# Count matrix of a graph network built in half strips, partly between the sums that read it

### Which function is being tuned?

```python
def step(h, w):
    m = h @ w
    agg = jax.ops.segment_sum(m[src], dst, num_segments=n_nodes)
    gi = agg @ gru_wih.T + gru_bih
    gh = h @ gru_whh.T + gru_bhh
    ...
    r = jax.nn.sigmoid(ir + hr)
    z = jax.nn.sigmoid(iz + hz)
    n = jnp.tanh(i_n + r * h_n)
    return ((1.0 - z) * n + z * h, None)
h, _ = jax.lax.scan(step, h, conv_w)          # 5 steps
...
def layer(h, W, b):                           # 2 mean layers
    s = jax.ops.segment_sum(h[edge_src], edge_dst, num_segments=n)
    return jax.nn.relu((h + s / denom) @ W + b)
```

### What does the change do?

Batches have 8 windows instead of 10, and the unit of the build is a half strip (11 of them, 134 batches). The first half strip is built ahead of layer 0, with the message rows of layer 0 among its batches; each later one is built while TensorE multiplies the half strip before it, its batches being placed between the chunks (`PE_SHARE`, `DVE_SHARE`). Layer 0 reads its counts from `ring`, where they are made, and they are stored to HBM for the later layers. The batches use the PSUM banks of the gates (`psG`), so each waits for the other's readers. GpSimd no longer waits for the build before it gathers. Parts of the weights' preparation are put ahead of the build, and the degree counts go from layer 0 into layers 1 and 2. The plan's time for one gather is 1.335 us instead of 1.31, in all layers.

```diff
...
-BW = 10
-BPS = WPS // BW
+BW = 8
 SIDE = 512
-BUILD = ((1, BPS), (2, BPS), (3, BPS), (4, BPS), (6, -(-SIDE // (BW * WIN))), (0, BPS))
-BATCHES = sum(b for _, b in BUILD)
+HALF_WINDOWS = WPS // 2
+SECOND = HALF_WINDOWS - 2
+SPAN_OF_HALF = (WPS - SECOND) * WIN
+SKEW = H - SECOND * WIN
+MORE_WINDOWS = 14
...
-SPLITS, NORMS, CHUNKS, ROWS0 = 4, 8, 22, 50
+FIELDS2, MIDS, POWERS, COLUMNS2, M0_AT, M0_LAG, M0_KEPT = 0, 1, 2, 2, 4, 2, 5
...
-TURN = (0, 1, 2, 3, 5, 4, 6)
+HALVES = tuple((strip, b) for strip in range(5) for b in range(2)) + ((6, 0),)
+
+
+def batches_of(u):
+    strip, b = HALVES[u]
+    ranges = [(SECOND, WPS)] if b else [(0, HALF_WINDOWS)]
+    if strip == 6:
+        ranges.append((HALF_WINDOWS, HALF_WINDOWS + MORE_WINDOWS))
+    return [(u, strip, w0, w, min(BW, w1 - w), w1 - w0) for w0, w1 in ranges for w in range(w0, w1, BW)]
+
+
+BATCHES = [batch for u in range(len(HALVES)) for batch in batches_of(u)]
+BUILT = [sum(batch[0] <= u for batch in BATCHES) for u in range(len(HALVES))]
+PE_SHARE, DVE_SHARE = (0, 3, 2, 3, 2, 2, 0), (0, 3, 2, 3, 2, 0, 0)
+AHEAD = 2
+
+
+def batches_in(u, c, share):
+    if u + 1 >= len(HALVES):
+        return range(0)
+    total, lead = BUILT[u + 1] - BUILT[u], sum(PE_SHARE) - sum(share)
+    marks = [lead + sum(share[:c]), lead + sum(share[:c + 1])]
+    marks = [total - (sum(PE_SHARE) - x) if total > sum(PE_SHARE) and x > lead else x for x in marks]
+    return range(BUILT[u] + marks[0], BUILT[u] + marks[1])
...
+TURNS = ((0, 1, 2, 3, 4, 5, 6),) + ((0, 1, 2, 3, 5, 4, 6),) * 6
+TURN = TURNS[1]
...
+FIRST = {}
+for k in range(5):
+    FIRST[2 * k + 1] = [(0, "sums_a", k), (0, "gates0", k)]
+    FIRST[2 * k + 2] = [(0, "sums_b", k), (0, "gates1", k), (3 if k < 4 else 2, "rows", k)]
+FIRST[10] += [(2, "sums", 5), (2, "gates0", 5), (4, "gates1", 5), (6, "rows", 5)]
...
+
+def units(layer):
+    return len(HALVES) if layer == 0 else UNITS
 
 
 def stages(layer, n, c):
+    if layer == 0:
+        return [(stage, 0, strip) for when, stage, strip in FIRST.get(n, ()) if when == c]
     of = layer - 1 if n == 0 else layer
     if of < 0:
...
-            clock += DENSE_US * (min(2 * CUTS[c + 1], TILES) - 2 * CUTS[c]) * DENSE[n][1] / W
+            width = DENSE[n][1] if layer else SIDE + P if n == len(HALVES) - 1 else H
+            clock += DENSE_US * (min(2 * CUTS[c + 1], TILES) - 2 * CUTS[c]) * width / W
+            if layer == 0:
+                clock += BATCH_US * len(batches_in(n, c, PE_SHARE))
             chunks = []
             while begun is not None and len(used) < GT * NCH:
                 i = len(used)
                 when = max(begun, issued[-1] + GATHER_US if issued else 0.0, used[i + 1 - SLOTS] if i >= SLOTS else 0.0) + GATHER_US
-                if when + LANDING_US > clock and (n, c) != (UNITS - 1, STRIPS - 1):
+                if when + LANDING_US > clock and (n, c) != (units(layer) - 1, STRIPS - 1):
...
+        ring = sb("ring", [P, 2 * PAIRS * SPAN_OF_HALF // 2])
+        ring_more = sb("ring_more", [P, PAIRS, MORE_WINDOWS * WIN], i16)
...
-        def built(k):
-            buffer = arena if k % 2 == 0 else ring
-            return buffer[:, 0:SB // 4]
+        def half_counts(u):
+            n = PAIRS * SPAN_OF_HALF // 2
+            return ring[:, u % 2 * n:(u % 2 + 1) * n].bitcast(i16).rearrange("p (q d) -> p q d", q=PAIRS)
...
+            def half_store(u):
+                strip, b = HALVES[u]
+                to = A_s[strip, :, :].rearrange("p (q d r) -> p q d r", q=PAIRS, r=2)
+                of = half_counts(u).bitcast(u8).rearrange("p q (d r) -> p q d r", r=2)
+                sp.wait_ge(s["evicted"], BUILT[u])
+                if strip == 6:
+                    n = HALF_WINDOWS * WIN
+                    more = ring_more[:, :, :].bitcast(u8).rearrange("p q (d r) -> p q d r", r=2)
+                    sp.dma_start(to[:, :, 0:n, :], of[:, :, 0:n, :]).then_inc(kept[u % 2], 16)
+                    sp.dma_start(to[:, :, n:SIDE, :], more[:, :, 0:SIDE - n, :]).then_inc(kept[u % 2], 16)
+                elif b:
+                    sp.dma_start(to[:, :, H:W, :], of[:, :, SKEW:SKEW + H, :]).then_inc(kept[u % 2], 16)
+                else:
+                    sp.dma_start(to[:, :, 0:H, :], of[:, :, 0:H, :]).then_inc(kept[u % 2], 16)
...
-            pool.wait_ge(s["counts_ps"], BATCHES)
-            pool.wait_ge(s["hot_set"], 2 * BATCHES)
...
+            def evict(n):
+                u, _, w0, w, count, _ = BATCHES[n]
+                counts = half_counts(u) if w0 < HALF_WINDOWS else ring_more[:, :, :]
+                d = (w - w0) * WIN
+                to = counts[:, :, d:d + count * WIN].rearrange("p q (w r) -> p w q r", r=WIN)
+                of = psG[:, 2 * (n % 2):2 * (n % 2) + 2, :].rearrange("p a (i c) -> p (a i) c", c=P)[:, 0:count, 0:PAIRS * WIN]
+                act.wait_ge(s["counts_ps"], n + 1)
+                if w == w0:
+                    ring_free(act, u)
+                act.activation(to, of.rearrange("p w (q r) -> p w q r", r=WIN), ACT.Copy).then_inc(s["evicted"], 1)
...
+            def hot(n):
+                _, strip, w0, w, count, all_windows = BATCHES[n]
+                c, m, r = strip * WPS + w, count // 2, (w - w0) // 2
+                if n >= 2:
+                    dve.wait_ge(s["counts_ps"], n - 1)
+                if w == w0:
+                    if n:
+                        dve.wait_ge(s["hot_set"], 2 * n)
+                    strip_rel(c, all_windows // 2)
+                my.did(dve.tensor_tensor(hot_q[:, n % 2, 0:m, :, :], couples(qT, c, count).unsqueeze(2).broadcast_to((P, m, PAIRS, 2)),
+                                         iota_h[:, 0:PAIRS, :].unsqueeze(1).broadcast_to((P, m, PAIRS, 2)), ALU.is_equal))
+                dve.tensor_tensor(hot_lo[n % 2][:, 0:m, :, :], couples(loT, c, count).unsqueeze(2).broadcast_to((P, m, P, 2)),
+                                  iota_h[:, :, :].unsqueeze(1).broadcast_to((P, m, P, 2)), ALU.is_equal).then_inc(s["hot_set"], 1)
+                my.after()
+                dve.tensor_tensor(hot_mv[:, n % 2, 0:m, :, :, :], hot_q[:, n % 2, 0:m, :, :].unsqueeze(3).broadcast_to((P, m, PAIRS, WIN, 2)),
+                                  hot_rel[:, r:r + m, :, :].unsqueeze(2).broadcast_to((P, m, PAIRS, WIN, 2)),
                                   ALU.mult).then_inc(s["hot_set"], 1)
-
...
...
+            def leading(u):
+                return range(BUILT[u], BUILT[u] + AHEAD) if u + 1 < len(HALVES) else range(0)
 
...
+            def degree_mark(k):
+                my.did(dve.tensor_scalar(counted, mid[0:WROWS, :, :], float(marks[k]), None, ALU.is_lt))
+                my.after()
+                my.did(dve.tensor_reduce(cum[0:WROWS, k, :], counted, X, ALU.add))
+                my.after()
...
+            for u in range(len(HALVES)):
+                for c in range(STRIPS):
+                    todo = stages(0, u, c)
+                    for stage, of, strip in todo:
+                        if c == 0 and stage in ("gates0", "gates1"):
+                            for n in leading(u):
+                                hot(n)
+                        gru(of, strip, stage)
+                    if c == 0 and not todo:
+                        for n in leading(u):
+                            hot(n)
+                    for n in batches_in(u, c, DVE_SHARE):
+                        hot(n)
+                    for j in tile_ends(0, u, c):
+                        if j + 2 < GT:
+                            edge_onehot(j + 2)
...
+                        if layer in (1, 2) and not todo and c > 3 and marked <= len(marks):
+                            if marked < len(marks):
+                                degree_mark(marked)
+                            else:
+                                degrees()
+                            marked += 1
...
+            def batch(n):
+                count = BATCHES[n][4]
                 pe.wait_ge(s["hot_set"], 2 * n + 2)
                 if n >= 2:
                     pe.wait_ge(s["evicted"], n - 1)
-                for w in range(BW):
-                    last = pe.matmul(banks[:, 3 * (n % 2) + w // 4, (w % 4) * P:(w % 4) * P + PAIRS * WIN],
-                                     hot_lo[:, n % 2, w // 2, :, w % 2],
+                if done["gates"]:
+                    pe.wait_ge(s["rz"], 2 * done["gates"])
+                    pe.wait_ge(s["n_in"], done["gates"])
+                for w in range(count):
+                    last = pe.matmul(psG[:, 2 * (n % 2) + w // 4, (w % 4) * P:(w % 4) * P + PAIRS * WIN], hot_lo[n % 2][:, w // 2, :, w % 2],
                                      hot_mv[:, n % 2, w // 2, :, :, w % 2].rearrange("p q r -> p (q r)"), start=True, stop=True)
                 last.then_inc(s["counts_ps"], 1)
-                if n == NORMS:
-                    pe.wait_ge(s["sq_set"], 1)
-                    for k in range(2):
```

(102 more changed lines are left out.)

368 lines of the change are left out of this document (167 added, 201 removed).

### What did one profiled run look like?

One profiled execution on the slowest core, in us unless ns is written; L12 is line 12 of the kernel. 1 busy time (PEld: TensorE's weight loads), 2 busy tenths in 40 slices (PEclk: granted clock), 3 DMA queues, 4 the chain that ended last, 5 costly groups with the idle time before them and its releaser, 6 DMA issues.

```text
span 2387.7 us, 32996 instructions
## 1 busy us (share of the span) xinstructions
PE 2171.7 (91%) x13508; PEld 1366.0 (57%) x13508; DVE 830.2 (35%) x1532; ACT 493.2 (21%) x611; POOL 1325.0 (55%) x1285
## 2 busy tenths in 40 slices
PE   5566799999999999999999999999989999899993
PEld 2455565566656666566665666666655565555552
DVE  4998933333112331123311233233353011112132
ACT  3777411122111221112211122122231000100000
POOL 2000377760777707777077770777700777637773
PEclk8557799999999999999999999999999999999996
DMA  4225565544555455554555545555554665656762
GB/s 122 98 121 214 180 235 165 188 111 164 178 187 189 119 167 176 188 183 126 167 177 189 189 120 167 185 185 181 181 153 137 199 215 182 211 194 220 249 203 66
DMA packets 180956, 410.88 MB, mean 172 GB/s; under 512 B 30319, under 2 KB 114541, under 8 KB 180030
## 3 DMA queue, kind: packets, MB, share of 16 engines
q1 hardware_dynamic: 76294, 276.35, 34.0%
q0 software_dynamic: 41040, 84.20, 12.6%
q10 hardware_dynamic: 63464, 48.15, 6.6%
HBM read 341.15 MB, written 67.44 MB: 171 GB/s over the span
## 4 chain that ended last, share of the span: by engine, by line
PE 75%; DVE 9%; POOL 7%; DMA 4%; issue 3%; ACT 1%; POOLq 0%; ACTq 0%; DVEq 0%
PE banks L1275 53%; POOL scratch L442 7%; PE banks L1358 4%; PE banks L1359 3%; PE banks L1360 3%; DMA scratch<-m_rows,idxT 3%; PE banks L1349 3%; DVE scratch L805 2%; DVE scratch L808 2%; PE banks L1350 2%; PE banks L1389 2%; PE banks L1432 1%; PE banks L1267 1%; DVE scratch L803 1%; PE banks L1242 1%
## 5 line engine op out<-in xcount | busy, mean ns | idle before, releaser
L442 POOL DMA_INDIRECT scratch<-m_rows,idxT x1260 | 1306.5, 1037 | 935.9 <-issue 350.0
L1275 PE MATMUL banks<-ring,parts 128*128 128x448 fp8e3 (+1 forms) x4312 | 851.6, 356 | 5.4 <-ACT arena L645 3.0
L1275 PE MATMUL banks<-ring,arena 128*128 128x448 fp8e3 (+1 forms) x3234 | 640.9, 356 | 9.9 <-DVE arena L1029 9.0
L1275 PEld LDWEIGHTS banks<-ring,parts 128*128 128x128 f16 x4312 | 416.4, 98 | 397.0 <-issue 20.3
L1275 PEld LDWEIGHTS banks<-ring,arena 128*128 128x128 f16 x3234 | 313.1, 98 | 306.5 <-issue 15.6
L1349 PE MATMUL banks<-scratch 128*128 128x128 fp8e3 x1260 | 168.7, 221 | 56.4 <-DMA scratch<-m_rows,idxT 54.8
L1242 PE MATMUL banks<-scratch 128*128 128x125 f16 x1010 | 112.7, 288 | 85.5 <-DVE scratch L808 80.9
L1033 DVE SCALAR_TENSOR_TENSOR arena<-banks,c_hh,arena 128x448 f32<-128x448 f32 x70 | 47.9, 684 | 365.0 <-ACT arena L547 364.8
L1349 PEld LDWEIGHTS banks<-scratch 128*128 128x128 f16 x1260 | 123.2, 98 | 82.2 <-DMA scratch<-m_rows,idxT 61.7
L1350 PE MATMUL banks<-scratch 128*128 128x128 fp8e3 x1260 | 168.9, 221 | 0.0
L547 ACT ACTIVATE arena<-banks,c_gate 128x448 f32<-128x448 f32 x70 | 44.4, 635 | 548.6 <-PE banks L1360 548.6
(11 more groups left out here) (220 smaller groups left out, 1812.4 us busy)
## 6 DMA issues: line engine op xcount, KB each, us to landing
ring<-pair_counts SPq DMA_DIRECT2D x136, 896.0 KB, 4.6
ring<-pair_counts SPq DMA_DIRECT2D x102, 672.0 KB, 4.1
scratch<-m_rows,idxT POOLq DMA_INDIRECT x1260
scratch<-edge_hot SPq DMA_DIRECT2D x60, 288.0 KB
pair_counts<-ring SPq DMA_DIRECT2D x3, 5600.0 KB, 16.6
ring<-pair_counts SPq DMA_DIRECT2D x28, 512.0 KB, 4.1
m_rows<-parts ACTq DMA_DIRECT2D x28, 448.0 KB, 3.3
pair_counts<-arena SPq DMA_DIRECT2D x2, 5600.0 KB, 16.8
```

The lines of the kernel that those rows point to most:

```text
L442: pool.indirect_dma_start(edge_rows[:, n % SLOTS, :], None, rows_d[layer % 2], bass.IndirectOffsetOnAxis(ap=idxT[:, i:i + 1], axis=0), bou ...
L1275: return pe.matmul(psA[:, b, 0:width], m_rows[layer % 2][:, t, part, :], pair[:, b * H:b * H + width, r], start=t == part == 0, stop=t == ...
```

### What were the times without the change?

| what | value |
|---|---|
| time, median of 3 runs | 2385.56 us (2384.36 to 2387.56) |
| the profiled execution, its time | 2389.68 us |
| its span, first to last instruction | 2387.7 us |
| mean granted TensorE clock | 0.940 |
| PE busy | 2171.7 us (91%) |
| VectorE busy | 830.2 us (35%) |
| ScalarE busy | 493.2 us (21%) |
| GpSimd busy | 1325.0 us (55%) |
| PE busy from 272 to 592 us | 308.6 us |
| VectorE busy from 272 to 592 us | 128.8 us |
| PE batch products, L1242, 1010 of them | 112.7 us busy |
| GpSimd gathers, L442, 1260 of them | 1037 ns each |
| ScalarE batch evictions, L489, 54 whole ones | 1567 ns each |
| PE idle before L1349, ended by gathered rows | 54.8 us |

### Did it help?

Run time went down by 4.0%.

| | before | after |
|---|---|---|
| time, median of four runs | 2386.56 us | 2292.69 us |
| span of the profiled execution | 2387.7 us | 2292.7 us |
| first dense product of layer 0 | 272.7 us | 95.2 us |
| first dense product of layer 1 | 574.2 us | 498.2 us |
| layer 0 (between these two) | 301.5 us | 403.0 us |

The changed kernel takes 0.9603 of the time before, 95% interval 0.9577 to 0.9629: 94 us less. The last three rows split the difference of the two profiled spans, 95.0 us, into 177.5 us less ahead of layer 0, 101.5 us more in it, and 19.0 us less behind it.

What follows compares the result with a forecast made beforehand. VectorE was taken to set the time before layer 0, TensorE from there. 2385.6 - 154 (start) + 73 (products) + 35 (stalls) + 3 (reload) - 12 (placing) = 2331 us, range 2298 to 2378.

Steps and rivals of the forecast that it cites:

- the time that stays ahead of layer 0: Before layer 0: 12 of 134 batches, 19 us of VectorE, plus about 45 us of other work; first dense product at 118 us.
- about 45 us: Ahead of layer 0, beside the 12 batches: weight bounds, scales, chunk fields, message rows and latencies were to stay.
- The term was -154 us: Ahead of layer 0: first dense product at 118 us instead of 272.7, 154 us saved.
- Products of 73 us: In layer 0: TensorE multiplies 122 batches in its own stream, 0.6 us for eight windows at full clock, +73 us.
- stalls of 35 us: In layer 0: two operand buffers, shared PSUM banks and 1.25 us evictions cost about 3 us per half strip, +35 us.
- a reload of 3 us: At the end of layer 0: reloading the ring adds 3 us.
- The later placing of gathered chunks: TensorE's waits for gathered rows: takes some of their 54.8 us, -12 us.
- The feared way to a slower kernel: Layer 0: VectorE's 16-bit operations hold up gathers, TensorE stalls about 110 us more, 2440 us; chance of slower 0.09.
- a gather needs only the gap between two short operations: Layer 0's gathers beside VectorE's batches: the reason against a full hold-up, adding about 0.2 us to each gather.

### Why was the prediction wrong?

The direction was right and the size was not: 2331 us were predicted with a range from 2298, and 2293 came. The predicted gain was 55 us, the measured one 94 us. The mechanism was named rightly, less building ahead of layer 0 against a longer layer 0; what failed most is the size of one term, the time that stays ahead of layer 0.

The main cause of the gain is that the count matrix is no longer built ahead of the first layer. Before, VectorE built all of it, 101 batches at 1.91 us, and the first dense product came at 272.7 us; now it comes at 95.2 us, and layer 0, with 122 batches among its products, grows from 301.5 to 403.0 us. That is 177.5 us less and 101.5 us more. With the planned gather time put back to 1.31 us and the rest of the change kept, the kernel still had 0.9694 of the time before (0.9678 to 0.9710). That rest also holds batches of 8 windows instead of 10 and some preparation of the weights that was moved forward; no run takes these apart, but the moved preparation is 9.2 us of VectorE's time, small beside 177.5 us.

Point by point:

- **The start of layer 0 was mis-sized, and this is the largest miss.** The prediction kept "about 45 us" of weight bounds, scales, chunk fields, message rows and latencies beside 12 batches of 19 us, and put the first dense product at 118 us. The batches took 18.5 us. Everything else took 23.7 us of the 42.2 us between 53 and 95.2 us: 7.6 us are the low parts of the message rows, 10.0 us other operations, and 6.1 us idle time of VectorE. Of the 21 us between that and the estimate, 9.2 us are the weight bounds and the largest hidden value, which now run before 53 us, mostly where VectorE had waited for the edge keys; this was not free, as the first operation of the build starts at 58.25 us instead of 54.70. The other 12 us cannot be assigned to one operation, since the prediction gave its 45 us as one lump. The timeline of VectorE after, with the two longest of these operations:

```profile
33.64 3.41 DVE L858 TENSOR_REDUCE mx<-hT 128x1 f32<-128x3136 f32 x1
39.39 0.43 DVE L878 TENSOR_SCALAR ring<-arena 126x512 int32<-126x512 int32 x1 [2.34 <-DMA arena<-edge_keys,at_i]
...
42.97 3.40 DVE L858 TENSOR_REDUCE mx_more<-hT 128x1 f32<-128x3136 f32 x1
```

  The kernel before had this gap:

```profile
30.00 0.17 DVE L757 TENSOR_SCALAR at_i<-found 126x10 int32<-126x10 f32 x1
37.80 0.43 DVE L762 TENSOR_SCALAR ring<-arena 126x512 int32<-126x512 int32 x1 [7.63 <-DMA arena<-edge_keys,at_i]
```

  The term was -154 us and came to -177.5 us.
- **The price inside layer 0 came out near its sum.** Products of 73 us, stalls of 35 us and a reload of 3 us were predicted, 111 us, and 101.5 us measured. The products were over-sized. In the chain of the changed kernel, 16 of them take 0.94 to 0.95 us at full clock:

```profile
118.72 0.95 PE banks L1384 x16
```

  That is 0.47 us for a batch of eight where 0.6 was estimated (half of the 1.23 us that ten took at half clock would have given 0.49), and about 55 us for the 924 windows of the 122 batches. TensorE's busy time in the layer grew by 64.5 us; the other 9 or 10 us are not assigned, but its granted clock there was 0.96 instead of 0.98. The idle time grew by 37.0 us. Of that, 8.7 us came from one place that the prediction had not seen, row stores that hold ScalarE's queue.
- **What holds layer 0 at that length was only in part what the prediction named.** It named operand buffers, shared banks and evictions, and the waits in the trace are of that kind: TensorE waited 37.2 us for VectorE's operands. But shortening that work gave little back. With TensorE's batch products cut to an eighth, layer 0 took 392.4 us; with VectorE's operands cut to a quarter 387.9 us; with both 383.3 us; with most evictions cut too 375.8 us, 27 of the 101.5 us less. This is no full price of the batches: VectorE was still busy 169.6 us in the layer, against 120.8 us in the kernel before, while TensorE's waits for gathered rows rose from 6.7 to 31.6 us and its granted clock fell from 0.96 to 0.93. What the prediction left out is the lag of the gathers. They read the message rows of layer 0, and the stores of these rows end late. The 180 gathers in the kernel after and in the kernel before (shortest, median and longest in ns, first and last start in us):

```profile
L534 POOL DMA_INDIRECT scratch<-m_rows,idxT x180: 992/1028/3360, 114.9 to 375.3; - x180
L442 POOL DMA_INDIRECT scratch<-m_rows,idxT x180: 996/1000/3435, 271.8 to 526.8; - x180
```

  The first starts 19.7 us after the layer's first product (0.9 us ahead of it before), they follow each other at 1.45 us (1.42 before), and the last starts 280 us into the layer, while TensorE's fixed order asks for them from the sixth chunk of the first half strip on; another 123 us of the layer lie behind that last start, where 47 us did before. With the chunks planned later in layer 0, and nothing left out, the layer took 389.8 us. With the second half strip also built ahead and the row stores spread among its batches, so that the layer starts when the gathers do, it took 375.0 us with 110 whole batches in it. How the 101.5 us divide between operands, gathers, the fixed order and the clock stays open.
- **The later placing of gathered chunks was under-sized.** The prediction took 12 us of 54.8. With 1.335 us instead of 1.31 us a gather in the plan as the only change to the kernel before, it gave 17.6 us, a ratio of 0.9932 (0.9916 to 0.9949), and in the changed kernel 0.9694 - 0.9603 = 0.0091 of the time before, 22 us.
- **The feared way to a slower kernel did not come.** One gather had taken 3.16 us while a 2.55 us VectorE operation ran, and a held-up gather for each 16-bit operation would have added 110 us. The mean gather of layer 0 went from 1.12 to 1.15 us. The prediction's reason was that a gather needs only the gap between two short operations, at about 0.2 us each. The trace of the changed kernel bears out the reason: the 73 gathers of layer 0 that began while one of the batches' two 1000- or 1024-element operations ran took 1.13 to 1.17 us in the mean, the 55 that began while VectorE ran nothing 1.00 us, and the eight that began in a 2304-element operation of 2.5 us 2.80 us. Taken over all gathers the price was 0.03 us, not 0.2. The Trainium skill, SBUF — State Buffer, section "SBUF: two separate sides", describes the port pair that VectorE and GpSimd share as a lock that one side holds for its whole instruction while the other blocks. The 3.16 us gather agrees with it on GpSimd's side; on VectorE's side no hold-up shows here, as the 1024-element operation took 687 ns with gathers running and 686 ns without.

The misses add up: 23.5 us at the start, 9.5 us in layer 0 and 7 us behind it make 40 us, and 2331 - 2293 is 38 us.

### What carries over to other kernels?

Before pricing the serial piece that a change leaves, place its operations one by one in the idle gaps of the timeline: here 9 of the 45 us that were taken to stay on the path had been moved forward, mostly into waits for transfers, and 12 more were not there. A build that one engine paces while another idles is worth moving between the other's work even if it stretches that work, 101.5 us for 177.5 us here; but once it is there, its parts have no price of their own: cutting most of the moved work brought back only 27 us, as waits for gathered rows and a lower granted clock took its place. Plans that place late-arriving data need the supplier's measured pace and true start: 0.025 us per gather was worth 17.6 us in the kernel before, and a start planned 20 us later, with a slower pace, shortened layer 0 by 13.2 us.

### What did the runs show of the hardware?

- Four stores of message rows of 448 KB each held ScalarE's issuing queue for 11.64 us, and with it the casts behind them, though each of these has nothing to do with the stores:

```profile
96.68 4.43 ACTq L594
101.15 4.50 ACTq L594
105.70 0.96 ACT gate_in L611
```

- The chain's share of an engine did not say what a change of that engine's schedule is worth. From 95 to 480 us GpSimd had 6.7% of the chain in the changed kernel; with the planned gather time at 1.31 us this was 22.9%, and layer 0 was 403.0 us in the one and 403.5 us in the other.
- The granted clock of TensorE, as a share of its upper level of 2.4 GHz, was lower where it idled more: over layer 0 it was 0.98 with 10.7 us idle in the kernel before, 0.96 with 47.7 us idle in the changed kernel, and 0.93 with 58.8 us idle when all three shares of the batches were cut. The clock took back part of what the cuts gave: the dense products of layer 0 (`L1435`) were busy 222.8 us in the changed kernel and 230.5 us with both VectorE's and TensorE's shares cut.
